# Convolution steps inside the last steps of attention 1, and weighted sums transposed

## The diff under test

The convolution is no longer a block: a class holds its steps, and attention 1 calls convolution step s on every engine at the end of its own step 34 + s. Attention 1 runs on to step 78 for that. Buffers of the convolution lie in query and key stacks whose groups have been used (two slots of the one, one of the other), and it waits for the last use; its PSUM banks are those of attention 1, each behind its last use. Taps and bias are prepared in four steps, not in one go. In both attentions the weighted sums are transposed, and the pattern matrix is gone; the view that VectorE reads has 32 columns for a pair of heads instead of 18. The bias product of the output projection moves one step later in attention 0, as its columns now overlap another product's.

```diff
...
-    step.then(g.memset(m.gather[:, :, :], 0.0))
-    step.then(g.affine_select(out=m.gather[:, :, :], in_=m.gather[:, :, :], compare_op=ALU.not_equal, fill=1.0,
-                              base=0, pattern=[[-VM, 4], [-1, 2 * VW]], channel_multiplier=1))
...
-def attention(nc, m, a, k, p, layer):
+def attention(nc, m, a, k, p, layer, sem, out):
     QUERY, MAX_TURN, MAX_COPY, KEY, WEIGH, OUT_TURN, OUT_PROJ, ADD = 6, 7, 8, 10, 11, 12, 13, 14
     C_TURN, K_PROJ, X_TURN, Q_PROJ, V_PROJ = 0, 1 - layer, 1, 2, 6
-    STEPS = B + ADD
+    STEPS = B + ADD if layer == 0 else CONV_AT + ConvTail.STEPS
...
+        if layer == 1:
+            room = [buffer[i][:, :, :].rearrange("p h s -> p (h s)") for buffer, i in zip((qs, ks, qs), ROOM_SLOTS)]
+            conv = ConvTail(nc, m, a, p, k, sem, st, out, room)
...
-        by_q = tail_bank[:, 0:H * VW].rearrange("p (h w) -> p h w", h=H)
-        o_proj, spare = tail_bank[:, H * VW:H * VW + D], tail_bank[:, H * VW + D:]
+        by_q = tail_bank[:, 0:2 * P].rearrange("p (u w) -> p u w", w=VM)[:, :, 0:2 * VW].rearrange("p u (c w) -> p u c w", c=2)
+        o_proj, spare = tail_bank[:, 2 * P:2 * P + D], tail_bank[:, 2 * P + D:]
...
+            if layer == 1:
+                conv.sync(sp)
...
+                if layer == 1 and step >= CONV_AT:
+                    conv.gpsimd(pl, step - CONV_AT)
...
+                if layer == 1 and step >= CONV_AT:
+                    conv.scalar(act, step - CONV_AT)
...
+                if layer == 0 and step == INVERT_STEP + 1:
+                    dve.wait_ge(p.projected, 2)
+                    v.tensor_tensor(m.bo[:, :], spare[:, :], m.bo[:, :], ALU.add)
                 if tail is not None:
-                    v.reciprocal(rec[:, :], by_q[:, :, DH]).then_inc(recip, 1)
+                    v.reciprocal(rec[:, :].rearrange("p (u c) -> p u c", c=2), by_q[:, :, :, DH]).then_inc(recip, 1)
                     if tail >= 2:
                         dve.wait_ge(o_turned, tail - 1)
                     dve.wait_ge(recip, tail + 1)
-                    v.tensor_tensor(o_tok[tail % 2][:, :].rearrange("p (g d) -> p g d", g=H), by_q[:, :, 0:DH],
-                                    rec[:, :].unsqueeze(2).to_broadcast([P, H, DH]), ALU.mult).then_inc(o_ready, 1)
+                    v.tensor_tensor(o_tok[tail % 2][:, :].rearrange("p (u c d) -> p u c d", c=2, d=DH), by_q[:, :, :, 0:DH],
+                                    rec[:, :].rearrange("p (u c) -> p u c", c=2).unsqueeze(3).to_broadcast([P, H // 2, 2, DH]), ALU.mult
+                                    ).then_inc(o_ready, 1)
...
+                if layer == 1 and step >= CONV_AT:
+                    conv.vector(dve, step - CONV_AT)
...
                 if layer == 0 and step == PROJECT_STEP:
                     pe.wait_ge(p.summed, SUMMED)
                     pe.wait_ge(p.small_in, 9 * 16)
-                    mm.matmul(spare[:, 0:2], m.ones[:, :], part_sums[:, :], start=True, stop=True)
-                    mm.matmul(spare[:, 4:4 + D], m.bv[:, :].to_broadcast([P, P]), m.wo[1][:, :], start=True, stop=True
+                    mm.matmul(spare[:, 0:2], m.ones[:, :], part_sums[:, :], start=True, stop=True).then_inc(p.projected, 1)
+                if layer == 0 and step == PROJECT_STEP + 1:
+                    pe.wait_ge(p.inverted, 1)
+                    mm.matmul(spare[:, :], m.bv[:, :].to_broadcast([P, P]), m.wo[1][:, :], start=True, stop=True
                               ).then_inc(p.projected, 1)
-                if pv == 0:
+                if layer == 0 and pv == 0:
                     pe.wait_ge(p.late_made, LATE_MADE)
                 if pv is not None:
                     for i in range(2):
-                        last = mm.matmul(tail_bank[:, 72 * i:72 * i + 72], wv[pv % 2][:, i, :],
-                                         m.gather[:, :, :].rearrange("p u w -> p (u w)"), start=True, stop=True)
+                        last = mm.transpose(tail_bank[:, P * i:P * i + P], wv[pv % 2][:, i, :], m.id32[:, :])
                     last.then_inc(gathered, 1)
...
+                if layer == 1 and step >= CONV_AT:
+                    conv.tensor(pe, step - CONV_AT)
+class ConvTail:
+    UP_LAG, WHOLE_LAG = 5, 10
+    GATE_LAG, LEV_LAG, DOWN_LAG, ADD_LAG = UP_LAG + 1, WHOLE_LAG + 1, WHOLE_LAG + 2, WHOLE_LAG + 3
+    STEPS = B + ADD_LAG
+    BIAS_OPS = 8
+    def __init__(self, nc, m, a, p, k, sem, st, out, room):
+        def s(name):
+            return sem("c_" + name)
+        def sb(name, shape, dt=F32):
+            return st.enter_context(nc.sbuf_tensor("c_" + name, shape, dt))
+        self.nc, self.m, self.p, self.k, self.out = nc, m, p, k, out
...
+        used = [0, 0, 0]
+        def take(i, shape, dt=F32):
+            words = math.prod(shape[1:]) * (2 if dt == F32 else 1)
+            part = room[i][0:shape[0], used[i]:used[i] + words]
+            used[i] += words
+            assert used[i] <= H * GT
+            part = part if dt == F16 else part.bitcast(F32)
+            return part if len(shape) == 2 else part.rearrange("p (a b) -> p a b", a=shape[1])
+        self.taps = take(0, [P, 3, CF])
+        self.xp = [take(0, [P, GB, S + 2]) for _ in range(2)]
+        self.xn, self.whole = take(0, [P, GB, D]), take(0, [P, GB, D])
+        self.bias, self.pick_bias = take(0, [BR, CF], F16), take(0, [BR, P], F16)
+        self.amax2 = [take(0, [P, 4, GB]) for _ in range(3)]
+        self.xq, self.bias_in = take(1, [P, GB, D]), take(1, [BR, CF])
+        self.th = [take(1, [P, CF]) for _ in range(2)]
+        self.whole2 = [take(1, [P, CF]) for _ in range(2)]
+        self.lev2 = [take(1, [P, CF], F16) for _ in range(2)]
+        self.lev2_t = [take(1, [P, CB, S], F16) for _ in range(2)]
+        self.hid = take(2, [P, 2 * GB, CF])
+        self.up_bank, self.level_bank = m.bank[0:2], m.bank[2:4]
+        self.head_bank, self.down_bank = m.bank[6], (m.bank[7], m.bank[4])
+    def group_at(self, step, after):
+        g = (step - after) // GB
+        return g if (step - after) % GB == 0 and 0 <= g < NG else None
+    def batch_at(self, step, lag):
+        return step - lag if 0 <= step - lag < B else None
...
+    def gpsimd(self, pl, step):
+        gp, m = self.nc.gpsimd, self.m
+        if step == 0:
+            pl.wait_ge(self.k.by_key, 4 * (B + ROOM_FREE[0]))
+            for i in range(2):
+                last = gp.memset(self.xp[i][:, :, :].rearrange("p b s -> p (b s)"), 0.0)
+            last.then_inc(self.padded, 1)
+            gp.memset(self.pick_bias[:, :], 0.0).then_inc(self.padded, 1)
...
+    def prepare(self, dve, step):
+        v, m, bc, bias = self.nc.vector, self.m, self.bias_in, self.bias
+        def op(k):
+            if k == 0:
+                return v.tensor_scalar(bc[:, :], m.cb[0:BR, :], 0.5, None, ALU.mult)
+            if k == 1:
+                return v.tensor_copy(bias[:, :], bc[:, :])
+            if k == 2:
+                return v.tensor_tensor(bc[:, :], bc[:, :], bias[:, :], ALU.subtract)
+            if k == 3:
+                return v.tensor_scalar(bc[:, :], bc[:, :], 2.0 ** 6, None, ALU.mult)
+            if k == 4:
+                v.tensor_copy(bias[32:64, :], bc[32:64, :])
+                return v.tensor_copy(bias[64:BR, :], bc[64:BR, :])
+            if k == 5:
+                return v.tensor_tensor(bc[64:BR, :], bc[64:BR, :], bias[64:BR, :], ALU.subtract)
+            if k == 6:
+                return v.tensor_scalar(bc[64:BR, :], bc[64:BR, :], 2.0 ** 6, None, ALU.mult)
+            return v.tensor_copy(bias[64:BR, :], bc[64:BR, :])
+        if step < 3:
+            v.scalar_tensor_tensor(self.taps[:, step, :], m.w_t[:, W1C:W1C + CB, :].rearrange("p c f -> p (c f)"), 0.5,
+                                   m.cw[:, step, :], ALU.mult, ALU.mult).then_inc(self.tapped, 1)
+        for k in range(2 * step, 2 * step + 2):
+            if k >= 1:
+                dve.wait_ge(self.prepared, k)
+            op(k).then_inc(self.prepared, 1)
...
+    def vector(self, dve, step):
+        v, m, p, k = self.nc.vector, self.m, self.p, self.k
+        if step == 0:
+            dve.wait_ge(k.by_key, 4 * (B + ROOM_FREE[0]))
+            dve.wait_ge(p.conv_in, 2 * 16)
+        g = self.group_at(step, 0)
+        if g is not None:
+            dve.wait_ge(k.o_added, B + GB * g + GB)
+            norm_stats(self.nc, dve, self.norm, At(0, g, NG, NG), self.rows(g))
+        if 0 <= step < self.BIAS_OPS // 2:
+            self.prepare(dve, step)
+        t = self.batch_at(step, self.GATE_LAG)
+        if t is not None:
+            dve.wait_ge(self.tanhed, t + 1)
+            if t == 0:
+                dve.wait_ge(k.by_key, 4 * (B + ROOM_FREE[2]))
+            if t >= 2 * GB:
+                dve.wait_ge(self.quantised, t - 2 * GB + 1)
...
+    def tensor(self, pe, step):
+        mm, m, k = self.nc.tensor, self.m, self.k
+        t = self.batch_at(step, self.UP_LAG)
+        if t is not None:
```

(225 more changed lines are left out.)

233 lines of the change are left out of this document (removed).

## The program it belongs to

```python
x = x + _L0_xattn_ref(_layernorm(x), ctx, ...)   # banded, 16 query heads, 1 key/value head
x = x + _L0_ffn_ref(_layernorm(x), ...)          # routed experts
...
# attention of layer 1
q, k, v = proj(query, Wq, bq), proj(key, Wk, bk), proj(value, Wv, bv)
attn = softmax(einsum('bhqd,bhkd->bhqk', q, k) / sqrt(8))
ctx = einsum('bhqk,bhkd->bhqd', attn, v)
return ctx.transpose(0, 2, 1, 3).reshape(B, Sq, 128) @ Wo.T + bo
...
# FFN of layer 1 (bit_linear: activations to 8 bits a row, weights ternary)
h = bit_linear(x, w1)                                  # 128 -> 512
h = depthwise_conv1d(h.transpose(0, 2, 1), conv_w, conv_b).transpose(0, 2, 1)   # 3 taps
return bit_linear(silu(h), w2)                         # 512 -> 128
```

## The kernel as it stood

| what | us |
|---|---|
| measured time, median | 730.0 |
| the profiled execution's own time | 730.33 |
| its span | 728.6 |
| TensorE busy, of the span | 563.1 |
| VectorE busy | 440.5 |
| ScalarE busy | 404.7 |
| GpSimd busy | 303.4 |
| TensorE busy in 30 to 230 us (attention 0) | 179.68 of 200 |
| TensorE busy in 420 to 520 us (attention 1) | 86.99 of 100 |
| TensorE busy in 620 to 700 us (convolution) | 73.48 of 80 |

### Profiler output for the unedited kernel

The page is one execution under the profiler, slowest core; times in us unless marked ns, Lnnn a source line. Parts: engine busy times, 40 slices in busy tenths (PEclk is TensorE's granted clock), DMA queues, the critical chain, the costliest instruction groups (busy, mean ns, idle before and its releaser), DMA issues. The chain is left out here.

```text
span 728.6 us, 15782 instructions
## 1 busy us (share of the span) xinstructions
PE 563.1 (77%) x5646; PEld 365.5 (50%) x5646; DVE 440.5 (60%) x1173; ACT 404.7 (56%) x857; POOL 303.4 (42%) x524
## 2 busy tenths in 40 slices
PE   3569999989977886576322788988899639999995
PEld 1235555646547542355111567777688514444442
DVE  5367777656553643289261777777777437666652
ACT  2126667657868433477611166575578414767776
POOL 8311114998026177277483442232200143554422
PEclk9988999999975589689655799999999859999996
DMA  6884532212000011512215545444340000000001
GB/s 171 155 216 76 106 46 41 35 19 33 2 2 1 4 51 55 151 31 59 75 31 71 84 53 67 61 66 51 45 52 4 2 0 1 14 16 16 16 15 44
DMA packets 46765, 37.16 MB, mean 51 GB/s; under 512 B 5984, under 2 KB 44128, under 8 KB 46688
## 3 DMA queue, kind: packets, MB, share of 16 engines
q1 hardware_dynamic: 42016, 31.54, 24.0%
q0 software_dynamic: 2048, 4.20, 2.3%
q10 hardware_dynamic: 2624, 0.41, 0.4%
HBM read 13.32 MB, written 9.44 MB: 31 GB/s over the span
## 5 line engine op out<-in xcount | busy, mean ns | idle before, releaser
L644 DVE TENSOR_REDUCE a_nmax<-bank 128x4 f32<-128x384 f32 (+1 forms) x256 | 152.7, 618 | 82.8 <-PE bank L784 45.2
L538 ACT ACTIVATE a_prob<-bank 128x512 f32<-128x512 f32 x256 | 148.0, 599 | 76.5 <-PE bank L804 39.7
L1637 PE MATMUL bank<-c_taps,c_xp 128*128 128x512 f32 x192 | 91.4, 613 | 5.5 <-ACT c_xp L1615 5.5
L828 PE MATMUL bank<-a_prob,a_vs 128*32 128x128 f32 (+1 forms) x1536 | 69.9, 315 | 0.6 <-ACT a_o_t L538 0.6
L302 POOL TENSOR_TENSOR a_mean<-a_bn 128x4 f32<-128x4 f32 x16 | 5.4, 336 | 144.1 <-DVE a_bn L288 143.7
L1637 PEld LDWEIGHTS bank<-c_taps,c_xp 128*128 128x128 f32 x192 | 35.1, 194 | 41.1 <-issue 33.4
L787 PE MATMUL bank<-a_ks,qs 127*128 127x128 f16 x512 | 45.4, 226 | 12.6 <-DVE a_nmax L644 9.2
L1546 DVE SCALAR_TENSOR_TENSOR c_hid<-c_th,bank 128x512 f32<-128x512 f32 x32 | 22.0, 686 | 51.1 <-ACT c_th L1622 51.0
L828 PEld LDWEIGHTS bank<-a_prob,a_vs 128*32 128x32 f32 x1536 | 40.1, 110 | 23.9 <-issue 14.6
L889 PE MATMUL bank<-id,a_xn 128*128 128x128 f32 x64 | 12.9, 336 | 50.2 <-DVE a_xn L337 50.2
L787 PEld LDWEIGHTS bank<-a_ks,qs 127*128 127x128 f16 x512 | 33.5, 101 | 21.7 <-DVE a_nmax L644 16.8
(11 more groups left out here) (241 smaller groups left out, 1289.3 us busy)
## 6 DMA issues: line engine op xcount, KB each, us to landing
qs<-a_hi SPq DMA_DIRECT2D x32, 128.0 KB
qs<-a_lo SPq DMA_DIRECT2D x32, 128.0 KB
h_sorted<-a_empty SPq DMA_DIRECT2D x5, 512.0 KB, 9.6
e_h_in<-h_sorted SPq DMA_DIRECT2D x10, 256.0 KB, 5.1
y_sorted<-e_y SPq DMA_DIRECT2D x10, 256.0 KB, 2.3
x_res<-in_x SPq DMA_DIRECT2D x8, 256.0 KB, 5.4
a_ctx_tok<-in_ctx SPq DMA_DIRECT2D x8, 256.0 KB, 9.1
a_ks<-a_hi SPq DMA_DIRECT2D x16, 128.0 KB
```

The costliest lines, as they stand in the source:

```text
L538: return f.activation(out, in_, func, **more)
L644: v.tensor_reduce(nmax[t % 2][:, 4 * u:4 * u + 4], src, AX.X, ALU.max, negate=True).then_inc(maxed, 1)
L828: last = mm.matmul(weighted_out[VM * u:VM * u + VM, S * i:S * i + WIDE], values[:, pv % GB, h if layer == 1 else c, :], probs[:, h:h + WID ...
L1637: mm.matmul(tile, xp[g % 2][:, t % GB, k:k + S], taps[:, k, :], start=k == 0, stop=False)
```

## Expected

TensorE was taken to bound the kernel at the end of attention 1, then to run dry before the convolution. The terms summed to 730 - 18 - 9 + 4 = 707 us, leaned to 705 us, between 693 and 718.

## On the chip

Run time went down by 2.6%.

The changed kernel takes 711.9 us (median of four, 709.81 to 713.53) against 730.52 us: a ratio of 0.9739, 95% interval 0.9704 to 0.9774, so 18.6 us faster. The profiled execution took 711.08 us, its span is 709.3 us. The share of busy time tells little of it: TensorE's is 77% before and after, with 548.8 us busy in place of 563.1.

What follows compares the result with a forecast made beforehand.

Steps and rivals of the forecast that it cites:

- The hole of 16.4 us and 2.2 us at the lower clock: Between attention 1 and convolution: moving convolution steps 0 to 4 removes TensorE's idle stretch and slow first up-matmuls, some 18 us.
- 4 us against it: Attention steps 34 on: VectorE's 9.46 us of preparing and norm, and engines waiting in order for both stages, cost 4 us.
- The remaining attention work fills in: Last attention steps: idle time there is filled too, so the forecast leans from 707 to 705 us.
- The turn: Weighted-sum gather, both attentions: two turns save TensorE 0.28 us in each of 64 batches, 18 us; half taken, 9 us.
- Shared steps in series: Steps 34 to 38 lose 2.5 us each, the seven behind about 11; without turn gain about 734 us; slower 0.05.

## Afterwards

### Why the prediction was right, and which of its terms were off

Two causes of like size share the 18.6 us. The main one is the overlap of the convolution's first steps with attention's last ones: the changed kernel with the convolution put behind the last attention step, all else kept, took 722.0 us against 711.9, so 10.1 us come from sharing the steps (11.2 if each is taken against the kernel before of its own job). The rest comes with the turn (the weighted sums transposed in place of the matmul against the pattern): alone in the kernel before it took 720.9 us, 8.5 less than the 729.46 of the kernel before in the same job. The split depends on the order: the overlap alone, with the pattern kept, took 722.8 us, only 6.6 less than 729.46.

- **The hole of 16.4 us and 2.2 us at the lower clock go, 18 us.** The mechanism was right. With nothing shared, TensorE waited 14.00 us ahead of the first turn of the convolution and its first six up-matmuls took 5.49 us; with the steps shared these began at 565.73 us with no wait ahead of them and took 2.74.
- **4 us against it, for VectorE's new work and the joint order.** This is the term that was mis-sized: 8 us went back, and of the 18 us about 10 arrived. In the shared steps TensorE waited 11.2 us, against 3.2 in the same steps with nothing shared. Of that, 5.6 us are waits for row maxima, as VectorE was full in attention steps 34 to 37 (9.72 and 9.48 of 10 us). Without the preparing of taps and bias on VectorE the kernel took 705.75 us and that wait fell to 1.6 us: this work alone took 6.15 us back (5.1 against each job's own kernel before), more than the whole allowance. The prediction read it as 9.46 us into an engine "three quarters busy"; but the work stood in four steps, and one of them had the norm, the maximum and the preparing together (TensorE waited 2.78 us at once).
- **The remaining attention work fills in, so the sum leans 2 us lower.** Only in part, and the lean has no support: TensorE's idle time in attention's last steps grew. Another 5.6 us of its waiting stand in the later shared steps, for ScalarE's copies (3.1 us) and in single steps without a shown releaser (2.5 us), and did not change without the preparing; with nothing shared the last steps had 2.6 us. Each engine holds both stages in one order. The trace is compatible with ScalarE being held by it: it stands idle for 2.65 us until the up-matmuls end, starts the convolution's tanh at 568.73 us, then attention's copy at 569.22, and TensorE, which needed that copy, goes on at 569.63. No run took that apart.
- **The turn: 18 us at most, half taken, 9 us.** 8.5 us were measured, close to it in part by luck. With an unused tile of the pattern's size left in its place, the turn took 724.75 us against that job's 730.71: 6.0 us from the turn itself, a third of 18. In attention 1 the lead grew by 0.6 us over 26 batches, which at 0.28 us each save 7.3: TensorE's waits for row maxima rose there from 8.1 to 10.4 us and those for the norm's rows from 9.5 to 10.6; the rest was not located. The other part of the 8.5 came from the later buffers' addresses, which nothing in the prediction named: 2.6 us if each kernel is taken against its own job's kernel before, 3.8 by the medians. The intervals of the two ratios, with and without the tile, overlap, so the time alone does not show it; the traces do, at the fourth batch of attention 0: its row maxima are turned at 51.3 to 51.9 us in the four kernels without the tile, and at 55.7 to 56.0 in the three that have the tile in its old place and nothing else shifted.
- **Shared steps in series, 734 us.** Its own terms, 730 - 18 + 12.5 + 11, give 735.5. It was half true: 6.09 us a step is almost the sum of attention's part and the up-matmuls, and the five steps ahead lost 7.5 us where 12.5 were feared. It did not eat the gain, since TensorE had useful work in most of that time, where it had none before.

So 705 us was forecast and 711.9 came, inside the range: the turn's term came out with the help of a side effect, and the gain of the move, 14 us net of the allowance, was 4 us too large, to which the lean added 2. Taken by the measured terms: 730.5 - 10.1 for the overlap - 8.5 for the turn with the addresses = 711.9; that it meets the time to the tenth is chance, as the terms come from two jobs.

The Trainium skill (TensorE: Matmul & The Clock Gate, Terms) gives the transpose mode as four times faster for float32. Here one float32 turn of 128 columns holds TensorE for 0.11 us (two from 530.22 to 530.44 us), and the float32 matmul of the output projection with as many columns 0.22 (565.51 to 565.73): twice, and the measurement decides.

### What to carry to other kernels

When a stage's head is moved into the tail of another, read its cost step by step: an engine that is three quarters busy on the mean can be full in the very steps that take the new work. Setup that needs no result of the earlier stage is a candidate for steps where its engine has room; no run here tried that placement, only that leaving it out gave 5 to 6 us. And a buffer that is removed moves all buffers behind it: to price an edit, leave a dummy of its size in one run.

### What the runs showed of the hardware

Addresses in SBUF, the memory on the core, moved the issue of one weight load between some 5.6 and 6.4 us, the turning of the fourth batch's row maxima in attention 0 by 4 us, and the whole time by 2.6 to 3.8 us, as far as two jobs can be compared. No smaller shift brought the whole effect: one of all later buffers by 32 bytes left the time at 730.47 us and the issue at 6.19, one of attention 0's own buffers by 96 bytes left them at 730.0 and 6.59, and moving the context and query stacks alone gave 728.95 us. With that last shift the issue fell to 5.53 us although the tile that the load writes had not moved. So the issue did not follow the place of that tile.

Worked out from the tiles' sizes, each rounded up to 32 bytes, the buffers behind the pattern began 160 bytes behind a multiple of 256 before, and 128 behind one after the change. The Trainium skill (DMA: Bandwidth & Descriptors, How a descriptor splits into AXI transactions) says that a transaction must start at an address that is a multiple of 256 bytes. Both places miss one. By the same working the shift of 96 bytes put the weights' tile on such a multiple, and its load became no faster; the traces here do not show single transactions, and no run put all these buffers on such a multiple.

Behind a wait of 2.78 us the first four matmuls still took 0.40 us, at the full clock; after them came a wait of 0.76 us, and from 556.5 to 559 us the granted clock was 0.50. In that stretch eight key matmuls took 1.06 us (at 558.20), against 0.62 us at 560.53, where the clock was 1.00 again.
